# A three-layer edge convolution with residual layernorm: DMA transfers cut into smaller pieces, masks copied into PSUM, and a backward fill of skipped rows laid out in 2 segments of 7 rows a step

## The diff under test

1. `next_rows`: a partition's 392 rows are cut into 2 segments (SEGS) of 196 rows, not 7 of 56; a step still covers 14 rows a partition in 28 steps, now as 7 rows (NEXT) in 2 segments, not 2 rows in 7 segments. A step thus has seven chained copies of 128x128 elements, not two of 128x448. The loads and stores move runs of 7 rows (1792 B), not of 2 (512 B). Ahead of it 2 and not 7 rows a partition are fetched for the segment ends (`after_rows`).
2. The masks of the copies are no longer brought by DMA (`ahead_skip`, `pair_same`). VectorE copies them from SBUF into an idle bank of `feat_ps` in PSUM, and TensorE's transposes wait until the bank is free again. The step of the fill moves from the end of VectorE's stage to its beginning.
3. `node_table`: still seven stores of 1848 KB, but each goes over all of a partition in eight runs of 7 rows (1848 B), not in one run of 56 rows (14,784 B). The places are filled in with two strided copies a store.
4. `same_run`: two DMAs of 64x512 bytes in each of the 98 groups of layer 0, not four of 64x25,088 bytes at group 35.

```diff
@@ -63,10 +63,11 @@
 PER = R // P
 PIECES = 7
 PIECE = PER // PIECES
+RUN = 7
 EARLY = 36
-SEGS = 7
+SEGS = 2
 SEG = PER // SEGS
-NEXT = 2
+NEXT = 7
 NEXT_CHUNKS = SEG // NEXT
 AHEAD = min(-(-(NEXT_CHUNKS + SLOTS) // SLOTS) * SLOTS, EARLY)
 STORE_LAG = 2 * SLOTS + 3
@@ -147,6 +148,10 @@
         arena = sb("arena", [P, PER * W])
         arena_at = [0]
 
+        def piece_of(rows_of):
+
+            return rows_of.rearrange("p (c a r) w -> p a c r w", a=PIECES, r=RUN)
+
         def carve(words, partitions=P):
             at = arena_at[0]
             arena_at[0] += words
...
...
@@ -232,6 +235,8 @@
         count_ps = hidden_ps[0:NG, 0, :]
         signs_ps = hidden_ps[0:NG, 1, :]
         prefix_ps = value_ps[0:NG, 0:1]
+        same_ps = [bank[:, 0:T // 2].bitcast(I32) for bank in feat_ps]
+        skip_ps = [bank[:, 0:SEGS * NEXT].bitcast(I32).rearrange("p (s r) -> p s r", s=SEGS) for bank in feat_ps]
         facts_ps = [bank.rearrange("p (t h) -> p t h", t=T)[:, :, 0:NG] for bank in
                     (feat_ps[0][:, :], feat_ps[1][:, :])]
         first_ps = mask_ps[0][0:1, 0:P]
...
...
@@ -455,7 +460,6 @@
             def load_ahead(c, k):
 
                 at = bass.ds(SEG - (c + 1) * NEXT, NEXT)
-                sp.dma_start(ahead_skip[k][:, :, :], skipped[:, :].rearrange("p (s r) -> p s r", s=SEGS)[:, :, at])                    .then_inc(ahead_skip_loaded[k], 16)
                 sp.dma_start(ahead[:, k, :, :, :], by_part(x).rearrange("p (s r) d -> p s r d", s=SEGS)[:, :, at, :])                    .then_inc(ahead_loaded[k], 16)
 
             def store_ahead(c, k):
@@ -504,7 +508,6 @@
                     load_index(i, k)
                     if late:
                         sp.dma_start(pair_idx[k][:, :], dst_word[:, cols(n)]).then_inc(pair_idx_loaded[k], 16)
-                        sp.dma_start(pair_same[k][:, :], same_prev[:, cols(n)]).then_inc(pair_same_loaded[k], 16)
                     else:
                         load_near(i, k)
                     if l == 0 and late is False:
@@ -698,6 +701,8 @@
                         else:
                             pe.wait_ge(near_loaded[k], 16 * (nears_before(l, k) + i + 1))
                         wait(pe, feat_copied, at + n - 1)
+                        if l == 0 and late is False and (not isinstance(n, int) or n <= NEXT_CHUNKS):
+                            wait_alone(pe, ahead_made, n)
                         if l:
                             wait(pe, feat_filled, at - NG + n - 1)
                         for t in range(T):
@@ -818,25 +823,23 @@
             act.wait_ge(place_in, 16)
             for a in range(PIECES):
                 act.wait_ge(x_in_arena[a], 16)
-                act.activation(node_rows[:, a * PIECE:(a + 1) * PIECE, D:W].bitcast(I32).rearrange("p j a -> p a j"),
-                               place_n[:, :, a * PIECE:(a + 1) * PIECE], ACT.Copy).then_inc(node_filled, 1)
+            for a in range(PIECES):
+                for b in range(2):
+                    last = act.activation(piece_of(node_rows)[:, a, :, :, D + b].bitcast(I32),
+                                          place_n[:, b, :].rearrange("p (c a r) -> p a c r", a=PIECES, r=RUN)[:, a, :, :], ACT.Copy)
+                last.then_inc(node_filled, 1)
                 act.wait_ge(node_filled, a + 1)
-                act.dma_start(by_part(node_table)[:, a * PIECE:(a + 1) * PIECE, :], node_rows[:, a * PIECE:(a + 1) * PIECE, :])\
+                act.dma_start(piece_of(by_part(node_table))[:, a, :, :, :].rearrange("p c r w -> p c (r w)"),
+                              piece_of(node_rows)[:, a, :, :, :].rearrange("p c r w -> p c (r w)"))\
                     .then_inc(node_stored, 16)
             act.wait_ge(node_stored, 16 * PIECES)
+            act.wait_ge(line_stored, 32)
 
             for l in range(L):
                 at = l * NG
 
                 def stages(i, k, late):
                     n = i * SLOTS + k
-                    if l == 0 and isinstance(n, int) and n == EARLY - 1:
-                        act.wait_ge(line_stored, 32)
-                        for c in range(2):
-                            for a in range(2):
-                                act.dma_start(same_run[xi_part(a), c * R // 2:(c + 1) * R // 2],
-                                              goes_on[a:a + 1, c * R // 2:(c + 1) * R // 2].broadcast_to([D, R // 2]))\
-                                    .then_inc(runs_in, 16)
                     if exists(n):
                         wait(act, hidden_made, 2 * (at + n - 1))
                         act.wait_ge(turned, at + n + 1)
@@ -871,6 +874,10 @@
                         s_next, use = (k + 1) % SLOTS, i + (k + 1) // SLOTS - early_uses()
                         act.wait_ge(paired[s_next], 16 * (T // 2) * (use + 1))
                         act.activation(near_half(0, s_next), paired_rows[s_next][:, :, :], ACT.Copy).then_inc(copied, 1)
+                    if l == 0 and exists(n):
+                        for a in range(2):
+                            act.dma_start(same_run[xi_part(a), bass.ds(n * G, G)],
+                                          goes_on[a:a + 1, bass.ds(n * G, G)].broadcast_to([D, G])).then_inc(runs_in, 16)
                     if has_step(l, g):
                         act.wait_ge(rows_made, at + g + 1)
                     if l < L - 1 and exists(g):
@@ -1040,25 +1047,33 @@
                     first = isinstance(n, int) and n == 0
                     if first:
                         dve.wait_ge(after_in, 16 * SEGS)
+                        dve.wait_ge(facts_made, 3)
                     else:
                         dve.wait_ge(ahead_made, n)
                     dve.wait_ge(ahead_loaded[k], 16 * (i + 1))
-                    wait_alone(dve, ahead_skip_loaded[k], 16 * (i + 1))
+                    wait_alone(dve, feat_copied, n)
+                    dve.tensor_copy(skip_ps[(k + 1) % 2], skipped[:, :].rearrange("p (s r) -> p s r", s=SEGS)
+                                    [:, :, bass.ds(SEG - (n + 1) * NEXT, NEXT)]).then_inc(skip_shown, 1)
+                    wait_alone(dve, skip_shown, n + 1)
                     later = after_rows[:, :, :] if first else ahead[:, (k - 1) % SLOTS, :, 0, :]
                     for r in range(NEXT - 1, -1, -1):
-                        dve.copy_predicated(ahead[:, k, :, r, :], ahead_skip[k][:, :, r:r + 1].broadcast_to([P, SEGS, D]), later)                            .then_inc(ahead_step if r else ahead_made, 1)
+                        dve.copy_predicated(ahead[:, k, :, r, :], skip_ps[(k + 1) % 2][:, :, r:r + 1].broadcast_to([P, SEGS, D]), later)                            .then_inc(ahead_step if r else ahead_made, 1)
                         if r:
                             wait_alone(dve, ahead_step, (NEXT - 1) * n + NEXT - r)
                         later = ahead[:, k, :, r, :]
 
                 def stages(i, k, late):
                     n = i * SLOTS + k
+                    if l == 0 and late is False and (not isinstance(n, int) or n < NEXT_CHUNKS):
+                        make_ahead(n, i, k)
                     if late and exists(n):
 
                         wait_alone(dve, copied, n - EARLY + 1)
-                        wait_alone(dve, pair_same_loaded[k], 16 * (i - early_uses() + 1))
+                        wait_alone(dve, feat_copied, n - 1)
+                        dve.tensor_copy(same_ps[k % 2], same_prev[:, bass.ds(n * T + 1, T // 2, 2)]).then_inc(same_shown, 1)
+                        wait_alone(dve, same_shown, n - EARLY + 1)
                         dve.copy_predicated(near_half(0, k)[:, 1:T:2, :],
-                                            pair_same[k][:, 1:T:2].unsqueeze(2).broadcast_to([P, T // 2, D]),
+                                            same_ps[k % 2].unsqueeze(2).broadcast_to([P, T // 2, D]),
                                             paired_rows[k][:, 0:T:2, :]).then_inc(chosen, 1)
                     if exists(n) and l == 0:
 
@@ -1129,11 +1144,8 @@
                             dve.scalar_tensor_tensor(value[1 - b][D:P, :], mask_ps[b][0:D, :], 0.0,
                                                      sums[b][0:D, 0:G], ALU.is_equal, ALU.mult).then_inc(behind_made, 1)
 
-                    if l == 0 and late is False and (not isinstance(n, int) or n < NEXT_CHUNKS):
-                        make_ahead(n, i, k)
-
                 if l == 1:
-                    dve.wait_ge(runs_in, 16 * 4)
+                    dve.wait_ge(runs_in, 16 * 2 * NG)
                 over_layer(dve, l, stages, lag=2, first=2 if l == 0 else 1)
```

More of the change, by code:

```diff
@@ L171, in program @@
         ahead = early[:, :].rearrange("p (k s r d) -> p k s r d", k=SLOTS, s=SEGS, d=D)
-        ahead_skip = [sb(f"ahead_skip{k}", [P, SEGS, NEXT], I32) for k in range(SLOTS)]
         after_rows = sb("after_rows", [P, SEGS, D])
@@ L206, in program @@
         pair_idx = [sb(f"pair_idx{k}", [P, T], I32) for k in range(SLOTS)]
```

(5 more changed lines are left out.)

## The program it belongs to

```python
def _edge_conv(x, src, dst, w1, bb1, w2, bb2):
    xi = x[dst]
    xj = x[src]
    m = jnp.concatenate([xi, xj - xi], axis=-1)
    h = jax.nn.relu(m @ w1 + bb1) @ w2 + bb2
    agg = jax.ops.segment_sum(h, dst, num_segments=N)
    cnt = jax.ops.segment_sum(jnp.ones((dst.shape[0],), h.dtype), dst, num_segments=N)
    return agg / jnp.maximum(cnt, 1.0)[:, None]
...
for l in range(3):
    x = _edge_conv(x, src, dst, W1[l], b1[l], W2[l], b2[l])
    if l < 2:
        x = jax.nn.relu(x)
...
x = _layernorm(x + gnn(x), axis=-1)
```

## Where the time went without the edit

| | us |
|---|---|
| median of three executions | 2186.29 (2181.28 to 2188.4) |
| the profiled execution, its own time | 2185.53 |
| span of the profile | 2183.7 |
| GpSimd (POOL) busy | 1588.1 (73% of the span) |
| TensorE (PE) busy | 1449.2 (66%) |
| VectorE (DVE) busy | 1270.0 (58%) |
| ScalarE (ACT) busy | 1268.9 (58%) |

### Profiler output for the unedited kernel

The page is one execution under the profiler, slowest core; times in us unless marked ns, Lnnn a source line. Parts: engine busy times, 40 slices in busy tenths (PEclk is TensorE's granted clock), DMA queues, the critical chain, the costliest instruction groups (busy, mean ns, idle before and its releaser), DMA issues.

```text
span 2183.7 us, 37524 instructions
## 1 busy us (share of the span) xinstructions
PE 1449.2 (66%) x6587; PEld 741.8 (34%) x6587; DVE 1270.0 (58%) x3215; ACT 1268.9 (58%) x2816; POOL 1588.1 (73%) x1662
## 2 busy tenths in 40 slices
PE   6850787666667676588888888778888898800000
PEld 2320344333333333244444444434444444400000
DVE  8980465323333333366666666556666666668787
ACT  7950454434444444355555555456666666668888
POOL 7774777757777777577777777577777777657776
PEclk9985899878998889799999999999999999955555
DMA  7766899642222222244434444345555555545555
GB/s 169 169 169 228 204 231 215 135 97 56 54 53 53 56 53 53 52 78 80 80 79 79 79 79 79 66 87 106 106 104 107 104 107 105 98 125 154 154 155 137
DMA packets 511015, 239.91 MB, mean 110 GB/s; under 512 B 377611, under 2 KB 479504, under 8 KB 509832
## 3 DMA queue, kind: packets, MB, share of 16 engines
q0 software_dynamic: 52704, 64.96, 17.7%
q1 hardware_dynamic: 318560, 88.40, 17.5%
q10 hardware_dynamic: 139720, 86.22, 14.8%
HBM read 142.62 MB, written 95.54 MB: 109 GB/s over the span
## 4 chain that ended last, share of the span: by engine, by line
POOL 48%; issue 26%; DMA 19%; DVE 3%; PE 2%; SPq 1%; ACT 1%; POOLq 0%; DVEq 0%; ACTq 0%
POOL rows L579 41%; DMA rows<-edge_rows,idx 8%; POOL paired_rows L602 5%; DMA idx<-start_of 2%; POOL rows L626 2%; DMA xi_rows<-rows 2%; DMA rows<-x_in,idx 2%; DMA pair_idx<-dst_word 2%; DMA idx<-dst_row 1%; DVE arena L1151 1%; PE feat_ps L704 1%; DMA rows<-node_table,idx 1%; PE value_ps L730 1%; DVE arena L1171 1%; DMA idx<-src_i 1%
## 5 line engine op out<-in xcount | busy, mean ns | idle before, releaser
L579 POOL DMA_INDIRECT rows<-edge_rows,idx x784 | 740.5, 944 | 268.8 <-issue 227.3
L762 PE MATMUL hidden_ps<-arena,w_sb 128*128 128x512 f32 x1176 | 613.4, 646 | 12.7 <-DVE arena L1074 4.5
L579 POOL DMA_INDIRECT rows<-node_table,idx x392 | 390.4, 996 | 119.5 <-issue 117.0
L852 ACT ACTIVATE arena<-value_ps,b_sb 64x256 f32<-64x256 f32 x588 | 276.1, 470 | 333.9 <-PE value_ps L730 317.4
L704 PE MATMUL feat_ps<-ident,rows 128*128 128x128 f32 x1176 | 198.2, 293 | 399.8 <-DMA rows<-node_table,idx 219.9
L868 ACT ACTIVATE arena<-hidden_ps,b_sb 128x512 f32<-128x512 f32 x588 | 394.8, 686 | 84.8 <-PE hidden_ps L762 68.3
L844 ACT ACTIVATE arena<-feat_ps 64x512 f32<-64x512 f32 (+1 forms) x294 | 174.3, 593 | 408.2 <-PE feat_ps L704 379.3
L730 PE MATMUL value_ps<-arena,w_sb 128*64 128x256 f32 x2352 | 350.6, 423 | 0.4 <-ACT arena L868 0.4
L704 PEld LDWEIGHTS feat_ps<-ident,rows 128*128 128x128 f32 x1176 | 129.9, 146 | 636.3 <-issue 360.0
L1074 DVE TENSOR_TENSOR_SCAN arena<-arena,feat_ps 64x512 f32<-64x512 f32 (+1 forms) x196 | 250.5, 1278 | 155.6 <-PE feat_ps L704 152.4
L1102 DVE TENSOR_TENSOR_SCAN arena<-mask_ps,arena 65x512 f32<-65x512 f32 x196 | 250.4, 1278 | 140.8 <-ACT arena L852 140.2
(11 more groups left out here) (111 smaller groups left out, 1190.8 us busy)
## 6 DMA issues: line engine op xcount, KB each, us to landing
edge_rows<-made_all ACTq DMA_DIRECT2D x392, 128.0 KB
rows<-edge_rows SPq DMA_DIRECT2D x196, 128.0 KB
rows<-edge_rows,idx POOLq DMA_INDIRECT x980
node_table<-arena ACTq DMA_DIRECT2D x7, 1848.0 KB, 18.5
arena<-x_in ACTq DMA_DIRECT2D x7, 1792.0 KB, 11.8
early<-x_in SPq DMA_DIRECT2D x28, 448.0 KB, 5.2
next_rows<-early SPq DMA_DIRECT2D x28, 448.0 KB, 3.8
rows<-x_in SPq DMA_DIRECT2D x98, 128.0 KB
```

Source lines behind the costliest of these rows:

```text
L579: pool.indirect_dma_start(out=places[:, t, :], out_offset=None, in_=table, in_offset=bass.IndirectOffsetOnAxis(ap=idx[k][:, t:t + 1], axis ...
L762: pe.matmul(hidden_ps[:, h, :], w1_sb[:, l, h * P:(h + 1) * P], feat[b][:, :], start=True, stop=True).then_inc(hidden_made, 1)
L852: last = act.activation(value[b][0:D, e * G // 2:(e + 1) * G // 2], value_ps[e * D:(e + 1) * D, :], ACT.Identity, bias=b2_sb[e * D:(e + 1) ...
```

## Forecast, written ahead of the run

GpSimd's stream of gathers, 1.25 us each, was taken to set the pace up to and through layer 0. Three gains gave 2186 - 17 - 16 - 8 = 2145 us, with 2118 to 2172 as the range.

## On the chip

Run time went down by 2.2%.

| | us |
|---|---|
| before, median of 4 executions | 2184.97 (2181.28 to 2188.4) |
| changed, median of 4 executions | 2135.47 (2134.07 to 2138.52) |
| ratio, changed to before | 0.9776, 95% interval 0.9755 to 0.9796 |

The account below looks back on a forecast made before the run.

Parts of the forecast that it names:

- Large stores of the table in small pieces: Before the first table gather: small store to xi_rows gets through sooner, five after_rows fetches fewer; 17 us gained.
- The prediction's reserve: Stores of node_table may run slower in small pieces, so 17 us counted of up to 25.
- The broadcast of `same_run` at group 35 in four DMAs of 1.6 MB: GpSimd, between 415 and 455 us: broadcasts delay the index load; spread over 98 groups they hold nothing up; 16 us gained.
- Gathers stretched by the predicated copies: Groups 0 to 35: masks in PSUM may end the stretching of gathers, 20 us to be had, 8 counted.
- The chain of seven copies a step: VectorE, first groups: over 1 us more a step; if the bound, 70 us more, about 2223 us; slower 0.04.
- The later layers do not change: Layers after layer 0: no change in time claimed.

## Looking back

### Why the prediction was right, and which step of it was not

2145 us was predicted, with 2118 to 2172 as the range; the changed kernel took 2135.5 us against 2185.0, a ratio of 0.9776 (0.9755 to 0.9796). The bound was named rightly: GpSimd's stream of gathers, 1.25 us each. Cutting the two profiles at the same gathers, the 50.9 us between the spans are 19.6 us ahead of the first gather from `node_table`, 14.8 us in groups 0 to 35, and 16.5 us at group 36.

**The main cause is that small DMA transfers, which GpSimd waits for, no longer land late beside large ones.** Undone alone, the two parts of the change that cut large transfers up brought 10.3 us back ahead of the first gather from `node_table` and a wait of 16.7 us at group 36: some 27 of the 50.9 us between the profiled spans, or, by the median times, 7.5 + 13.5 = 21.0 of the 49.5 us. Gathers that are no longer lengthened beside VectorE's predicated copies are the second cause, with 20.7 us less 6 us that the new layout costs.

- *Large stores of the table in small pieces, counted as 17 us together with five fetches saved.* It was 19.6 us. With the runs of 56 rows a partition put back alone, GpSimd stood 15.9 us behind a 128 KB store again, and the kernel took 2143.0 us, 7.5 more than with runs of 7 rows; the first table gather came 10.3 us later. Between the two profiles the wait for that store fell from 19.2 to 1.8 us, five fetches less saved 6.2 us, and a new wait of 5.1 us for the table (0.3 of it issue) took some back: 17.3 + 6.2 - 4.8 = 18.7 of the 19.6 us. The prediction's reserve, that small pieces may slow the table, was right: the table was complete at about 196 us, not 187. The shorter runs also stretched the issue of the seven stores, which ended at 181.4 and not at 160.3 us, so that less had been issued ahead of the small store; which of the two let it by is not shown. By the Trainium skill, page "DMA: Bandwidth & Descriptors", section "Queues, rings and completion order", a DMA engine goes round its queues and leaves one only after a whole packet; this fits that the form of the stores, at the same bytes, moved the small store, but the trace does not show the order of packets.
- *The broadcast of `same_run` at group 35 in four DMAs of 1.6 MB, counted as 16 us.* It was 16.5. With the four large DMAs put back alone the wait was 16.7 us and the kernel took 2149.0 us, 13.5 more. Issued three groups apart, they still cost as much (2147.3 us, waits of 7.8, 4.0 and 4.9 us).
- *Gathers stretched by the predicated copies, counted as 8 us: 20 to be had by a mask in PSUM, less 12 for the longer chain.* It was 14.8, and this is the step that missed, in its size and in its reason. Against 0.944 us each, the 144 gathers of groups 0 to 35 were 20.2 us too long before and 0.5 us too short after, but PSUM is not what freed most of them: in the changed kernel with its masks in SBUF they were 0.6 us too long, and the time was the same (2134.6 us). In the kernel before, with VectorE copying each step's 14 mask words into the same SBUF tile and the masks' DMA dropped, they were 3.1 us too long, and the kernel took 2169.7 us, ratio 0.9939 (0.9922 to 0.9956). The step moved alone changed nothing (2183.1 us; 20.1 us too long). Nor was it the DMA traffic: with that DMA kept and its tile not read, the sum was 4.3 us. So what freed the gathers is the short VectorE copy that writes the masks just ahead of the predicated copies. It changes two things, who wrote the mask and which instruction stands ahead, and no run separates them. The traces point to the second: with masks brought by DMA, 52 of the 55 gathers nearest to a step's start were longer than 1.0 us where a scan of VectorE stood directly ahead of the copies, and none of the three where no scan did. Three gathers are few, and why a scan ahead should matter stays open; a short copy put between the scan and the predicated copies, with the masks still brought by DMA, was not run. The last 3 us go with the place of the mask: two copies of 448 elements had none with it in PSUM (-0.3 us) and 2.9 us with it in SBUF.
- *The chain of seven copies a step, counted at 12 us and feared as the bound of the first groups.* It did not become the bound, and its price was half of what was counted. VectorE spends 2.1 us a step in seven copies of 0.304 us, and GpSimd waited 9.5 us for indices, against 2.4 before. The 144 gathers took 185.4 us where 180 are the floor. With two rows a step and 7 segments, and all else as changed, they took 179.9 us and the kernel 2128.8 us (ratio 0.9754, 0.9735 to 0.9773), each execution faster than any of a seven-row kernel on the same chip (2134.0 to 2136.2 us). The new layout, taken alone, thus costs time: 5.6 us over these groups.
- *The later layers do not change.* Right: from the first gather of `next_rows` to the end, the spans differ by the one wait alone.

The Trainium skill, page "SBUF — State Buffer", section "Who interferes with whom", has a VectorE instruction with two inputs in SBUF contend with a GpSimd instruction that reads SBUF, one of them waiting until the other is through. If a gather, whose row numbers lie in SBUF, counts as such a reader, the rule would have it contend with a predicated copy that takes its mask and its rows from SBUF. In the kernel before, gathers did end with the copy beside them (one at 337.83 us, the copy at 337.86). The last 3 us agree with the rule as well, as they were there with the mask in SBUF and not with it in PSUM. The other 17 us do not follow from it alone: where VectorE made the mask, in SBUF too, a gather that began 0.37 us ahead of such a copy took its usual 0.94 us and the copy its usual 0.66. So two SBUF inputs are not enough for the large effect, and the measurement decides.

### What to carry to other kernels

Look for the one long wait of the engine that sets the pace, and ask which small transfer ended it and which megabyte ran beside it: storing 13 MB in runs of 1.8 KB, not 14.8 KB, and dealing 6.4 MB out in 32 KB a DMA, not 1.6 MB, gained 21 us here by the median times, though the stores themselves finished some 9 us later; spreading whole megabytes did not help. Compare the mean length of one instruction between stretches: a gather of 1088 ns in one and 943 in the other pointed at 20 us that no wait shows. When a change has several parts, run them one by one: here one part, the seven-row layout, took 6 us back from the others. And when a run moves a step, look at what stands directly ahead of it before and after: here the move left the same scan there, and so could not tell its effect.

### What the runs showed of the hardware that was not expected

- A gather's instruction on GpSimd lasted 0.94 us nearly always, but up to 2.39 us beside predicated copies whose masks had come by DMA and which followed directly on a scan of VectorE, and it ended within 0.12 us of them. With the mask written by a VectorE copy of 14 words (0.14 us) just ahead, the same copies, in the same tiles, left 3.1 of 20.2 us.
- The form of the stores, runs of 14,784 or of 1,848 bytes at the same 13.2 MB, decided whether a 128 KB store on another queue landed within GpSimd's run ahead (a wait of 1.8 us) or not (15.9 us). With the short runs an issue of such a store by ScalarE took up to 5.9 us, with the long ones less than 1.0.
- A chained `copy_predicated` on 128 partitions took 0.304 us for 128 elements and 0.666 us for 448: between these sizes 1.13 ns an element, so that seven short ones cost 2.1 us where two long ones of the same sum cost 1.3.
